# Attention steps written out, two row buffers that alternate, routing sums taken a step later, and a rearranged prologue

**Trace summary.** How to read it: one execution, slowest core, us unless ns; L and a number is a source line. 1 busy time by engine, 2 the same in 40 slices (tenths; PEclk the granted TensorE clock), 3 DMA queues, 4 the chain that set the end, 5 groups by cost and what they waited for, 6 DMA issues and landing times.

```text
span 1633.0 us, 33994 instructions
## 1 busy us (share of the span) xinstructions
PE 1416.5 (87%) x9648; PEld 1241.7 (76%) x9649; DVE 1125.1 (69%) x2340; ACT 753.0 (46%) x1780; POOL 667.2 (41%) x834
## 2 busy tenths in 40 slices
PE   6699999888987699999976888899988975899996
PEld 4588777777876599999955777777777864899785
DVE  5877877777776665555556777778677775777664
ACT  3344444434433433333334676576576563333332
POOL 2233753553454422222231344365356345433233
PEclk9699999999987799999997899999999987999998
DMA  5121341332264667867751013133133136787885
GB/s 166 47 79 33 130 149 69 114 130 85 79 229 149 219 212 241 260 198 211 215 160 32 29 34 127 35 105 128 61 102 109 62 148 214 246 285 243 244 258 165
DMA packets 106024, 236.95 MB, mean 145 GB/s; under 512 B 20493, under 2 KB 20621, under 8 KB 105264
## 3 DMA queue, kind: packets, MB, share of 16 engines
q1 hardware_dynamic: 78832, 150.67, 30.9%
q0 software_dynamic: 27072, 84.77, 13.7%
HBM read 150.70 MB, written 100.56 MB: 154 GB/s over the span
## 4 chain that ended last, share of the span: by engine, by line
PE 50%; DVE 20%; issue 9%; DMA 8%; POOL 7%; ACT 6%; DVEq 1%; SPq 0%; POOLq 0%; ACTq 0%
PE pA L846 13%; PE pW L871 9%; PE pW L710 7%; PE pW L741 7%; DMA second_slots<-plain,slot_u 6%; PE pA L724 4%; PE pA L833 4%; DVE split L1314 3%; ACT plain L947 2%; DVE den L1273 2%; PE pW L669 2%; POOL rstd L1723 2%; DVE less_mx L1263 2%; POOL first_slots L1762 2%; DVE plain L1286 2%
## 5 line engine op out<-in xcount | busy, mean ns | idle before, releaser
L846 PEld LDWEIGHTS pA<-split 128*128 128x128 f32 x1872 | 246.4, 193 | 43.5 <-issue 33.3
L846 PE MATMUL pA<-split 128*128 x1872 | 256.3, 287 | 21.6 <-DVE split L1583 17.2
L669 PE MATMUL pW<-split 128*128 128x512 f32 x768 | 199.7, 411 | 10.6 <-DVE split L1324 10.6
L1583 DVE TENSOR_TENSOR split<-pA,split 128x512 fp32r<-128x512 f32 x156 | 107.6, 690 | 139.5 <-ACT split L1124 139.2
L871 PE MATMUL pW<-split 128*128 x702 | 200.8, 412 | 1.2 <-DVE split L1597 1.0
L710 PE MATMUL pW<-split 128*128 128x512 f32 x768 | 199.6, 410 | 1.4 <-DVE split L1298 1.4
L669 PEld LDWEIGHTS pW<-split 128*128 128x128 f32 x768 | 145.3, 196 | 45.1 <-DVE split L1324 12.1
L1721 POOL TENSOR_SCALAR veps<-mv 128x1 f32<-128x1 f32 x128 | 30.9, 242 | 363.6 <-DVE mv L1242 297.8
L1753 POOL TENSOR_TENSOR plain<-plain,rden 128x1232 f32<-128x1232 f32 x64 | 144.2, 2253 | 79.4 <-DVE rden L1278 79.1
L710 PEld LDWEIGHTS pW<-split 128*128 128x128 f32 x768 | 146.3, 197 | 31.6 <-DVE split L1298 1.8
L741 PE MATMUL pW<-split 103*128 103x256 f32 (+1 forms) x1152 | 158.6, 301 | 7.5 <-DVE split L1314 7.5
(11 more groups left out here) (164 smaller groups left out, 2456.2 us busy)
## 6 DMA issues: line engine op xcount, KB each, us to landing
plain<-first_slots SPq DMA_DIRECT2D x78, 264.0 KB
plain<-half_results SPq DMA_DIRECT2D x78, 260.0 KB
plain<-first_slots SPq DMA_DIRECT2D x78, 256.0 KB, 3.4
plain<-second_slots SPq DMA_DIRECT2D x78, 256.0 KB, 3.3
plain<-x SPq DMA_DIRECT2D x62, 256.0 KB, 3.0
plain<-x_after_layer SPq DMA_DIRECT2D x62, 256.0 KB, 2.9
raw<-L_up SPq DMA_DIRECT2D x16, 512.0 KB, 8.1
first_slots<-x SPq DMA_DIRECT2D x8, 520.0 KB, 5.7
```

The source lines that it names most:

```text
L669: mm = pe.matmul(bank[:, :], oT[a][:, k, j * P:(j + 1) * P], wo[b][:, k, :], start=(k == 0 and i == 0), stop=(k == KD - 1 and i == 2))
L846: mm = pe.matmul(bank, xgT[u % 2][a][:, k, :], w_up[l][b][:, bass.ds(e * (KD * HID) + k * HID, HID)], start=(k == 0 and i == 0), stop=(k = ...
L1583: dve.tensor_tensor(xgT[u % 2][1], pA[:, u % 2, :].rearrange("p (k n) -> p k n", k=KD), f32(xgT[u % 2][0]), ALU.subtract).then_inc(S["xg_l ...
```

**Timings so far.**

| what | us |
|---|---|
| time, median of 3 (1636.8 to 1641.1) | 1640.47 |
| the profiled execution: its own time, its span | 1634.82, 1633.0 |
| busy in the span: PE, DVE, ACT, POOL | 1416.5, 1125.1, 753.0, 667.2 |
| share of the chain that ended last: PE, DVE, DMA, POOL | 50%, 20%, 8%, 7% |
| of it, landing of the scatter into second_slots | 5.7% |
| first scores of step 1 and of step 7, layer 0 | 101.13, 451.57 |
| first scores of step 1 and of step 7, layer 1 | 933.50, 1288.98 |
| PE busy in the stretch 147 to 205 (58.00 us) of steps of layer 0 | 52.85 |
| PE waits over the span: L681 for ACT L1006 (tiles of x, normed) | 48.1, 23 times |
| PE waits over the span: L690 for ACT L1013 (rows, normed again) | 24.7, 9 times |
| PE waits over the span: L750 (ranks) for DVE L1353 | 19.6, 16 times |
| DVE waits, 147 to 442: L1286 (residual) for the scatter's landing | 15.1, 8 times |
| attention of layer 0, first experts' matmul at; layer 1, attention from, experts at | 559.0; 833.4, 1391.0 |

**Computes.**

```python
x = x + _L0_xattn_ref(_layernorm(x), ctx_1024, ctx_1024, Wq, bq, Wk, bk, Wv, bv, Wo, bo)   # 16 heads of 32, D = 512
x = x + _L0_ffn_ref(_layernorm(x), w_gate, w_fc, w_proj)      # logits = x @ gate; top_k(logits, 2); softmax of the two
x = x + _L1_xattn_ref(_layernorm(x), ctx_1024, ctx_1024, mask, Wq, bq, Wk, bk, Wv, bv, Wo, bo)
x = x + _L1_ffn_ref(_layernorm(x), gate_w, Wu, Wv, Wo)        # sum over the two chosen experts, weighted
```

**Patch.**

- The hardware loop is gone: every step is written out on every engine.
- Rows of tiles 0 and 1 of the even steps below 7 lie in a second buffer, `tb_more`, a piece of `raw_8192`, into which expert weights are loaded from step 7 on; those loads wait until it is free.
- `ranks` and `place` of step t - 1 run in step t (2 to 7), behind the second half of the values; those of steps 7 and 8 stay at the end of their step. They have their own bank for it.
- The second half of the values comes ahead of the first scores of a step, on TensorE and on VectorE.
- GpSimd adds two biases and norms a tile first, then scatters tiles 2, 3, 0, 1 instead of 0, 1, 2, 3.
- In the prologue VectorE takes the statistics of the four tiles one after the other; keys' low parts, context values and their spreading move to other places of it, in layer 1 above all.

```diff
-BANK_OF_RANKS = 1
+BANK_OF_RANKS = [1, 2]
...
+        tb_more = raw_8192[:, 2 * kbd_cols:2 * kbd_cols + 2 * ROW].rearrange("p (j n) -> p j n", j=2)
...
+        def slot_of(t, j):
+
+            return j + ST if j < 2 and t % 2 == 0 and t < NS - 1 else j
+
+        def rows_of(t, j):
+            i = slot_of(t, j)
+            return tb_more[:, i - ST, :] if i >= ST else tb[:, i, :]
+
+        def freed(i, t, l):
+
+            uses = [sum(slot_of(s, j) == i for s in range(1, end) for j in range(ST)) for end in (t, NS + 1)]
+            return 16 * (l + 1) + 32 * (uses[0] + uses[1] * l)
...
-        def pipeline(eng, step, segments=SEGMENTS):
-            for a, b, row in segments:
-                if b - a == 1:
-                    step(a, row, **has(a))
-                else:
-                    with eng.Fori(a, b) as t:
-                        step(t, row, **has(None))
+        def pipeline(step, end=NS + 1):
+            for t in range(-1, end):
+                step(t, min(max(t, 0) // SB, BATCH - 1), **has(t))
...
@@ -503,6 +509,8 @@
                             fill_padding(t, (half_d, slot_d[1], slot_d[0])[j])
                     if isinstance(t, int) and t == NS - 1:
                         sp.wait_ge(S["sc_ready"], TILES * (l + 1))
+                        for i in (ST, ST + 1):
+                            sp.wait_ge(tb_free[i], freed(i, NS + 1, l))
...
-                for i in range(ST):
-                    sp.wait_ge(tb_free[i], 16 * (l + 1) + 32 * (NS * (l + 1) - 1))
+                for i in range(ST + 2):
+                    sp.wait_ge(tb_free[i], freed(i, NS, l))
...
@@ -630,7 +638,6 @@
                 pe.wait_ge(S["const_ready"], 1)
                 if l == 1:
                     keys(l)
-                    context_values(l)
...
@@ -660,6 +667,8 @@
                         if j % 2 == 0:
                             pe.wait_ge(S["ot_lo"], 8 * (t - 1) + 2 * j + 4 + 2 * TILES * l)
                         wait_bank(pe, ("O", j), t, l)
+                        if 2 <= t < NS and BANK["O", j] == BANK_OF_RANKS[1]:
+                            pe.wait_ge(S["rank_done"], t + (NS + 1) * l)
                         if j == 0:
                             pe.wait_ge(S["wo_lo"], l + 1)
...
@@ -742,11 +751,14 @@
                                                    start=(c == 0 and i == 0), stop=(c == NCH - 1 and i == 2))
                             mm.then_inc(S["ov_ready"], 1)
 
-                    def ranks():
-
-                        pe.wait_ge(S["hot_ready"], t + NS * l)
-                        wait_bank(pe, "ranks", t, l)
-                        pfx = pW[BANK_OF_RANKS][:, 0:(ST + 1) * 2 * E]
+                    def ranks(s):
+
+                        pe.wait_ge(S["hot_ready"], s + NS * l)
+                        if s < t:
+                            pe.wait_ge(*unit_read(("V", 4 + BANK_OF_RANKS[1]), t, l))
+                        else:
+                            wait_bank(pe, "ranks", t, l)
+                        pfx = pW[BANK_OF_RANKS[s < t]][:, 0:(ST + 1) * 2 * E]
...
                     for j in range(ST):
+                        if o and j == 0:
+                            values(1)
+                            if 2 <= t < NS:
+                                ranks(t - 1)
                         if sc:
                             scores(j)
-                        if o and j == 0:
...
-                            if start and l == 0 and j == 1:
+                            if start and j == 0:
                                 context_values(l)
-                            if start and l == 0 and j == 2:
-                                spread(l, 0)
-                                spread(l, 1)
-                            if start and l == 0 and j == 3:
-                                spread(l, 2)
-                                spread(l, 3)
-                                spread(l, 4)
-                                spread(l, 5)
-                            if start and l == 1 and j < 3:
-                                spread(l, 2 * j)
-                                spread(l, 2 * j + 1)
+                            if start and j > 0:
+                                spread(l, 2 * j - 2)
+                                spread(l, 2 * j - 1)
...
+                    if t >= NS - 1:
+                        ranks(t)
+
+                pipeline(step)
...
@@ -1067,6 +1073,9 @@
                             j = 2 * h + u
                             if sc:
                                 probabilities(j)
+                            if t == NS - 1 and j == 1:
+                                for i in (ST, ST + 1):
+                                    act.wait_ge(tb_free[i], freed(i, NS + 1, l))
...
-                if l == 1:
-                    query_weights(l)
+
+            def keys_low(l):
...
-                        wait_apart(dve, tb_free[j], 16 * (l + 1) + 32 * (t - 1 + NS * l))
-                        dve.tensor_tensor(tb[:, j, 0:D], pW[BANK["O", j]][:, :], x_res[:, i, :], ALU.add
+                        dve.wait_ge(tb_free[slot_of(t, j)], freed(slot_of(t, j), t, l))
+                        dve.tensor_tensor(rows_of(t, j)[:, 0:D], pW[BANK["O", j]][:, :], x_res[:, i, :], ALU.add
...
@@ -1355,26 +1364,33 @@
                                           ).then_inc(S["hot_ready"], 1)
                         dve.tensor_tensor(gap[:, :], top_v[:, :, 1], top_v[:, :, 0], ALU.subtract).then_inc(S["gap_ready"], 1)
 
-                    def place():
-
-                        link = chain("slot_step", 7)
-                        meta = tb[:, :, :].bitcast(U32)
-                        dve.wait_ge(S["prefix_ready"], t + NS * l)
-                        pfx = pW[BANK_OF_RANKS][:, 0:(ST + 1) * 2 * E].rearrange("p (j k e) -> p j k e", k=2, e=E)
+                    def place(s):
+
+                        link = chain("slot_step", 7, s)
+                        if s > 1:
+                            for j in range(ST):
+                                dve.wait_ge(tb_free[slot_of(s - 1, j)], freed(slot_of(s - 1, j), s, l))
+                        parts = [(0, ST, tb)] if slot_of(s, 0) == 0 else [(0, 2, tb_more), (2, ST, tb[:, 2:ST, :])]
+                        dve.wait_ge(S["prefix_ready"], s + NS * l)
...
-                        dve.wait_ge(S["ew_ready"], t + NS * l)
+                        dve.wait_ge(S["ew_ready"], s + NS * l)
...
+                        for a, b, rows in parts:
+                            dve.tensor_copy(rows[:, :, D + META:D + META + 1], v2[:, a:b].unsqueeze(2))
+                            dve.tensor_tensor(rows[:, :, D:D + 1], v2[:, a:b].unsqueeze(2), ew[:, a:b].unsqueeze(2), ALU.mult)
+                            last = dve.tensor_copy(rows[:, :, D + 1:D + 2].bitcast(U32), token[:, a:b].unsqueeze(2))
+                        link(last)
                         link(dve.tensor_scalar(token[:, :], token[:, :], float(ST * P), None, ALU.add))
                         dve.tensor_copy(slot_u[:, :, :], slot_f[:, :, :])
-                        dve.tensor_copy(meta[:, :, D + META + 1:D + META + 2], slot_f[:, :, 1:2]).then_inc(S["slots_ready"], 1)
+                        for a, b, rows in parts:
+                            last = dve.tensor_copy(rows[:, :, D + META + 1:D + META + 2].bitcast(U32), slot_f[:, a:b, 1:2])
+                        last.then_inc(S["slots_ready"], 1)
...
                     for j in range(ST):
+                        if o and j == 0:
+                            values(1)
+                            if 2 <= t < NS:
+                                place(t - 1)
                         if sc:
                             softmax_top(j)
-                        if o and j == 0:
-                            values(1)
-                        if start and j < ST - 1:
-                            norm(0, j + 1)
-                        elif x and j == 0:
+                        if start and j == 0:
+                            norm(0, 1)
+                            norm(0, 2)
+                            norm(0, 3)
+                            if l == 1:
+                                query_weights(l)
+                        elif x and not start and j == 0:
                             norm(t + 1, 3)
                         if o:
...
-                    if start and l == 1:
-                        context_values(l)
+                    if start:
+                        keys_low(l)
+                        dve.wait_ge(S["token_set"], l + 1)
+                        dve.tensor_copy(base[:, :, :], region[:, :, :]).then_inc(S["rank_done"], 1)
...
-                    if o:
-                        place()
+                    if t >= NS - 1:
+                        place(t)
 
                 dve.wait_ge(S["const_ready"], 1)
-                dve.wait_ge(S["token_set"], l + 1)
-                dve.tensor_copy(base[:, :, :], region[:, :, :]).then_inc(S["rank_done"], 1)
-                dve.wait_ge(S["rank_done"], (NS + 1) * l + 1)
```

(63 more changed lines are left out.)

16 lines of the change are left out of this document (6 added, 10 removed).

**Effect.** The edit cost 1.8% of the run time.

The changed kernel took 1666.51 us (median of 4, 1662.26 to 1667.02), the kernel before 1638.63 (median of 4, one more than in the table above). The ratio is 1.0176, with a 95% interval of 1.0145 to 1.0208. It became slower by 28 us, where 1605 was forecast. The profiled execution took 1666.78 us, its span is 1665.0; the one before had 1633.0.

A forecast was written before the change was run, and what follows sets the result against it. TensorE was taken to bound the attention steps, with small gaps from work order. Steps 30 us, each step 1 1 us and prologues 6 gave 38: 1640 to 1602, set at 1605 for later waits, range 1584 to 1630.

The forecast's parts named there:

- Who is waited for: Step boundaries: the first output projection waits 1.49 us for split values, since VectorE does place and tile 0's softmax first.
- Scores and ranks fill the gap: Step boundaries: with the second values first, scores and ranks fill TensorE's gap; part of 3.8 us at one boundary.
- The scatter no longer before the residuals: Attention steps: the scatter of tiles 0 and 1 no longer stands before their residuals; no separate size given.
- The clock: First output projection of a step: takes 4.58 us against about 3.0 elsewhere, 1.5 us of lower clock, counted as winnable.
- Place ahead of the softmax: VectorE, step start: place delays tile 0's softmax by some 2.1 us; layer 0's second scores wait perhaps 1.2 us.
- The sum: Whole kernel: steps 30 us, 1 us for each step 1, prologues 6 us; 38 us in all, 1640 to 1602.
- The gap taken for every boundary: Attention step boundaries: 3.8 us at one boundary, taken as 2.5 us net for each of six steps in two layers.
- The prologues: Both layers: statistics first removes most of the transposes' waits of about 3.3 us each; 3 us a layer, 6.
- The rival story of 1650 us: Place makes VectorE the limit, scores slip 2.1 us, held weights' loads lengthen both tails by 8 us; slower had 0.07.
- Tails and experts: Work after the attention steps: forecast to stay as it was.

**Why the prediction was wrong.**

**The main cause.** In the attention steps TensorE was stopped by the order of work on two other engines, and the two faults are of about the same size. First, the change put the second half of the values, the routing sums and the first scores one behind the other on TensorE, while ScalarE still copies those values only after the norm of tile 2 of the next step. The routing sums need one of the banks that hold the values, and waited 2.50 us for it ten times. With ScalarE's two calls swapped the kernel took 1651.7 us (ratio to the kernel before 1.0080 instead of 1.0176). Second, GpSimd's scatters left the time in which it is idle and went between norms that others wait for. With GpSimd's order put back alone (the scatters, one norm and one bias) the kernel took 1651.1 us (1.0083), with one scatter moved alone 1647.5 us (1.0059), and with GpSimd's order and ScalarE's swap together 1636.9 us (1.0001; 0.9978 to 1.0024). So these two edits undo the loss of 28 us. The swap on ScalarE isn't a step back to the kernel before, which has the same order there; it shows what the late read costs in the changed kernel, not what it cost before.

**Who is waited for: this step failed.** The prediction put the old wait of 1.49 us ahead of the first projection down to VectorE, which does place (the routing sums turned into row addresses) and the softmax first, and so expected that values first would fill the gap. VectorE was indeed busy until it split the values (339.03 us in the kernel before). But ScalarE was hardly earlier: it norms tile 2 at 337.78 and begins to copy the values only at 338.50, 5.0 us after TensorE began them (333.48). The change left that order alone, and the copy came 5.4 us after TensorE's start. The wait stayed, and now it was in front of the first scores, not behind them.

**"Scores and ranks fill the gap": failed.** The ranks (the routing sums) share a bank with the values whose late reading made the gap; they can't fill it. With the ranks put behind the scores their wait fell to 1.00 us, but the second scores then waited 1.78 us, the attention steps stayed as long, and the kernel took 1674.2 us. With the sums back at the end of their own step the stops of 2.50 us were gone too, yet the kernel took 1666.1 us, since TensorE waited elsewhere, ahead of the transposes of tile 3 above all (68.6 us instead of 48.4).

**The scatter no longer before the residuals: it came true, and no gain shows.** VectorE's waits for the landing of a scatter fell from 26.0 us to 1.6. What that was worth to TensorE was not measured alone. The price of a scatter is not the landing alone but also some 2.4 us of GpSimd's time per tile (1.08 and 0.97 us, with 0.30 between). The prediction put the place of these in GpSimd's order at nothing. With the last one put at the end of the step the kernel took 1647.5 us.

**The clock: seen, then used the wrong way round.** It was named as 1.5 us a boundary to be won. Instead the six steps of both layers lost 26.4 us in it (TensorE's busy time, 315.5 to 329.3 us and 318.6 to 331.3, for the same matmuls, granted clock 0.97 to 0.92), against 6.6 us more time without work. The same work at the two levels, 2.4 and 1.2 GHz (granted clock 1.00 and 0.50), took 1.57 and 2.84 us (scores) and 1.53 and 2.86 us (transposes).

**Place ahead of the softmax: priced right, not the cause.** The 1.2 us ahead of the second scores in layer 0 were measured as 1.2 to 1.5 once the stop at the ranks was gone. But with the whole routing back at the end of its step the kernel took 1666.1 us, as slow as the change: taking the sums a step later neither costs nor gains measurably while the other two faults stand.

**The sum.** For steps 2 to 7 of both layers 30 us were expected, and 1 us for each step 1; instead steps 1 to 6 of both layers lost 33.0 us. The gap taken for every boundary was read at one of them: in the kernel before, the first projection waited only 8 times in the whole span, 10.6 us in all. The prologues, taken as 6 us, gave 11.5 (101.1 to 93.3 us, and 100.2 to 96.5), up to TensorE's first work of step 1; in layer 0 two waits of 3.29 us fell to 0.28 each. Here the mechanism was right, the size too small. The rival story of 1650 us named place and held weights: it had the side right, place is not the cause, and the held weights were not tried. Tails and experts, forecast unchanged, are with step 7 10.5 us longer in the profiled executions: 5.9 between the start of step 7 and the experts, where loads of weights now wait for the second row buffer, 4.9 in the experts of layer 1, and 0.3 less in those of layer 0; no run tells why.

**What stays open.** With both faults mended the kernel is still not faster than before. In its twelve steps TensorE stands idle 9.8 us less than before the change (61.9 against 71.7) but works 14.0 us longer at the lower clock. Its longest waits are ahead of the transposes of tile 3, 63.7 us where it was 48.1. That wait hangs on a chain through VectorE, GpSimd and ScalarE; which of its links the change made longer was not tried. Place is one: GpSimd waited 3.60 us for the row addresses ahead of the first scatter at the boundary into step 4 of that run. Both mendings with the routing back at the end of its step were not run together. Nor were values first on TensorE and VectorE, the written-out steps, the second row buffer or the prologue undone alone.

**What to carry to other kernels.**

When work is moved earlier on one engine, read the order on the engine that frees its buffer: where the copy out of a buffer stands behind something that waits, it holds the next work that needs the buffer, and all that is in line behind that. Find where an engine that is off the critical path has its idle time before moving its jobs: with half of the scatters back in the wait, the kernel was 0.9% faster than with all between norms. And count a stop of TensorE with the lower clock behind it; here the clock cost four times the added idle time itself (26.4 against 6.6 us), so a stop that is split or moved need not be a gain.

**What the runs showed of the hardware.**

In the changed kernel one stop of 2.50 us was followed by scores of 2.84 us instead of 1.57 and a projection of 4.74 instead of 3.0, at a granted clock of 0.50: 3.0 us of lower clock, more than the stop. The next projection, begun 1.9 us after that one ended, took 3.04 us at 1.00. At another boundary, after the same 2.50 us, it was 2.04 and 4.11 us; the cost behind equal stops varies. A stop of 1.84 us ahead of the second transposes was followed by 2.86 and 4.50 us, where 0.78 us at the same place in the kernel before was followed by full clock (1.53 and 3.00). After 1.74 us at the same place in the run with ScalarE's calls swapped they also kept 1.53 and 3.00, so the length of the stop alone does not decide it.
